# Square roots of the normalisations' variances on GpSimd instead of ScalarE

## The diff under test

The square root in the normalisation stage becomes a GpSimd instruction that raises the shifted variance to the power one half, with a tile of constants 0.5 set once at the start. GpSimd now has a program in every normalisation stage; in the two before the LoRA layers it runs behind the copy that GpSimd already made there. ScalarE's wait and its square root in this stage are gone. The Newton step stays, and the square roots inside the rotary attention's operand stage (L528) stay on ScalarE.

```diff
--- before.py
+++ after.py
@@ -150,6 +150,7 @@
         @block.vector
         def _(dve):
             dve.memset(core.twos[:, :], 2.0)
+            dve.memset(core.half[:, :], 0.5)
 
     loaded.passed(16 * len(loads))
 
@@ -212,8 +213,12 @@
                     begin(sp)
                 sp.wait_ge(loaded.sem, loaded.at(16 * len(loads)))
 
-        if meanwhile:
-            block.gpsimd(meanwhile)
+        @block.gpsimd
+        def _(pool):
+            if meanwhile:
+                meanwhile(pool)
+            pool.wait_ge(variance_step.sem, variance_step.at(1))
+            pool.tensor_tensor(root[:, :], variance[:, :], core.half[:, 0:TILES], ALU.pow).then_inc(root_ready.sem, 1)
 
         @block.vector
         def _(dve):
@@ -251,8 +256,6 @@
 
         @block.scalar
         def _(act):
-            act.wait_ge(variance_step.sem, variance_step.at(1))
-            act.activation(root[:, :], variance[:, :], ACT.Sqrt).then_inc(root_ready.sem, 1)
             if token_major is None:
                 for c in range(CHUNKS):
                     act.wait_ge(turned.sem, turned.at(c + 1))
@@ -2229,6 +2232,7 @@
         core.masks_swapped = sb("masks_swapped", [P, MASKS_W], BF16)
         core.ident = field(core.const, CONST, "ident")
         core.twos = sb("twos", [P, P])
+        core.half = sb("half", [P, TILES])
         x_view = x_in.rearrange("b (t p) d -> p (b t) d", p=P)
         out_view = out.rearrange("b (t p) d -> p (b t) d", p=P)
```

## The program it belongs to

```python
def _layernorm(x, axis=-1, eps=1e-05):
    m = jnp.mean(x, axis=axis, keepdims=True)
    v = jnp.var(x, axis=axis, keepdims=True)
    return (x - m) / jnp.sqrt(v + eps)

x = x + _L0_attn_a_ref(_layernorm(x, axis=-1), ...)   # rotary attention, keys normalised again by head
x = x + _L0_ffn_ref(_layernorm(x, axis=-1), ...)      # experts chosen by a sigmoid router
x = x + _L0_attn_b_ref(_layernorm(x, axis=-1), ...)   # attention over pairs, with a second normalisation
x = x + _L0_ffn_ref(_layernorm(x, axis=-1), ...)
x = x + _L1_attn_a_ref(_layernorm(x, axis=-1), ...)   # gated recurrence: gelu and sigmoid
x = x + _L1_ffn_ref(_layernorm(x, axis=-1), ...)      # LoRA experts, softmax gate
x = x + _L1_attn_b_ref(_layernorm(x, axis=-1), ...)   # attention with linear biases
x = x + _L1_ffn_ref(_layernorm(x, axis=-1), ...)
```

## Baseline

| what | value |
|---|---|
| time, median of 3 runs | 1146.63 us (1145.69 to 1149.26) |
| the profiled execution's own time | 1148.71 us |
| its span in the profile | 1147.0 us |
| TensorE matmuls busy | 954.5 us (83%) |
| VectorE busy | 706.5 us (62%) |
| ScalarE busy | 592.7 us (52%) |
| GpSimd busy | 129.1 us (11%) |
| ScalarE table loads | 17, of 1.283 us each |

### Profiler output for the unedited kernel

How to read it: one execution, slowest core, us unless ns; L and a number is a source line. 1 busy time by engine, 2 the same in 40 slices (tenths; PEclk the granted TensorE clock), 3 DMA queues, 4 the chain that set the end, 5 groups by cost and what they waited for, 6 DMA issues and landing times. The chain is left out here.

```text
span 1147.0 us, 18855 instructions
## 1 busy us (share of the span) xinstructions
PE 954.5 (83%) x6682; PEld 488.8 (43%) x6682; DVE 706.5 (62%) x1572; ACT 592.7 (52%) x1111; POOL 129.1 (11%) x236
## 2 busy tenths in 40 slices
PE   4326999999969993899799787995589999996998
PEld 2212333333237772556577544553233333323554
DVE  4968899997054456476544664334889999704332
ACT  1222478878735763332377543334176777883333
POOL 0130112221100000000000010002121222211000
PEclk9655799999897997799699887998579999999799
DMA  3031111100010002000100001003511110001000
GB/s 97 28 115 51 35 52 30 30 2 2 1 56 1 0 1 92 1 0 1 55 1 0 10 1 34 0 0 95 135 29 30 58 30 3 3 1 33 1 10 27
DMA packets 22563, 33.03 MB, mean 29 GB/s; under 512 B 5824, under 2 KB 14400, under 8 KB 22080
## 3 DMA queue, kind: packets, MB, share of 16 engines
q1 hardware_dynamic: 22488, 32.04, 9.4%
HBM read 24.29 MB, written 7.34 MB: 28 GB/s over the span
## 5 line engine op out<-in xcount | busy, mean ns | idle before, releaser
L1150 ACT ACTIVATE probs<-score_ps 128x512 f32<-128x512 f32 (+2 forms) x640 | 308.8, 575 | 80.7 <-PE score_ps L1039 79.6
L1110 DVE TENSOR_REDUCE negmax<-side_ps 128x2 f32<-128x1024 f32 (+3 forms) x256 | 285.5, 1169 | 20.4 <-PE side_ps L1014 19.3
L1039 PE MATMUL score_ps<-q_stack,k_stack 54*128 54x512 bf16 (+3 forms) x768 | 172.1, 347 | 7.2 <-ACT probs L1150 3.0
L1062 PE MATMUL sums_ps<-probs,v_tok 128*9 128x512 f32 (+3 forms) x1536 | 164.0, 508 | 0.8 <-ACT sums L1140 0.5
L1014 PE MATMUL side_ps<-k_stack,q_stack 54*128 54x512 bf16 (+3 forms) x768 | 140.1, 368 | 10.2 <-DVE negmax L1110 8.4
L1505 DVE SCALAR_TENSOR_TENSOR x<-out_ps,share,x 128x128 f32 x256 | 72.1, 345 | 86.0 <-PE out_ps L1430 82.7
L1430 PEld LDWEIGHTS out_ps<-moe,square 128*128 128x128 f32 x768 | 100.2, 192 | 44.2 <-issue 42.4
L1178 POOL TENSOR_SCALAR_AFFINE_SELECT probs<-probs 128x512 f32<-128x512 f32 (+1 forms) x120 | 78.1, 665 | 279.0 <-ACT probs L1150 270.5
L1419 PE MATMUL hidden_ps<-xT,moe 128*128 (+1 forms) x192 | 101.5, 615 | 0.2
L1430 PE MATMUL out_ps<-moe,square 128*128 128x128 f32 x768 | 100.6, 275 | 0.0
L1039 PEld LDWEIGHTS score_ps<-q_stack,k_stack 54*128 54x128 bf16 x768 | 55.5, 96 | 99.1 <-ACT probs L1150 78.0
(11 more groups left out here) (201 smaller groups left out, 1185.7 us busy)
## 6 DMA issues: line engine op xcount, KB each, us to landing
moe<-w_moe SPq DMA_DIRECT2D x2, 1540.0 KB, 6.9
parts_rot<-parts SPq DMA_DIRECT2D x4, 768.0 KB, 3.7
parts_ali<-parts SPq DMA_DIRECT2D x4, 768.0 KB, 5.7
w_pair<-w_pair SPq DMA_DIRECT2D x1, 2561.0 KB, 8.8
w_lora<-w_lora SPq DMA_DIRECT2D x2, 906.0 KB, 4.8
q_stack<-parts_rot SPq DMA_DIRECT2D x16, 96.0 KB
k_stack<-parts_rot SPq DMA_DIRECT2D x16, 96.0 KB
q_stack<-parts_ali SPq DMA_DIRECT2D x16, 96.0 KB
```

Source lines behind the costliest of these rows:

```text
L1039: last = pe.matmul(score_slot(m)[:, at:at + b - a], k_stack[own(s), first + kt * P:first + (kt + 1) * P], q_stack[own(s), first + a:first ...
L1062: last = pe.matmul(sums_ps[j * SLOT:j * SLOT + DH + 1, a - half * CW:b - half * CW], v_tok[:, g * GROUP + j, kt, :], probs[:, (g * N + i) ...
L1110: last = dve.tensor_reduce(negmax[:, :, pair, first:first + step * (len(segments) - 1) + 1:step], bank[:, :, 0:len(segments) * n_keys * P] ...
L1150: act.activation(probs[:, u % PROBS_RING, j, 0:w], score_slot(m)[:, 0:w], ACT.Exp).then_inc(exp_done.sem, 1)
```

## Timing with the edit

Change in run time: +1.7%.

The changed kernel took 1168.8 us (median of 4 runs, 1167.55 to 1170.4), the kernel before beside it 1147.95 us (median of 4, 1145.69 to 1155.87). The medians are 20.9 us apart. The ratio, formed from the single runs and not from the medians, is 1.0166, with a 95% interval of 1.0134 to 1.0198: about 19 us slower. The profiled execution of the changed kernel took 1167.55 us, its span is 1165.8 us against 1147.0.

The account below looks back on a forecast made before the run. The prediction took the normalisation chain, with TensorE idle, as the bound: 1.2 us more per root, by nine 10.7 us, less 1.3 us for an open table load, 9 us slower: 1156 us, between 1146 and 1190.

Parts of the forecast that it names:

- The chain has no other work beside it: In nine normalisations, variance to first transpose runs alone with TensorE idle; 1.2 us more per root, by nine 10.7 us.
- a loop of 30 to 50 times an add: GpSimd's power on 128x16, estimated without any row showing one: 1.4 us against the root's 0.216 us.
- The table load ahead of the root is hidden: In the normalisation, the 1.28 us load starts with the stage and ends before the variance is ready; removing it gains nothing.
- the loads that the prediction called hidden at the router and the adapters: Loads at stage starts, after 0.3 to 0.5 us idle; ScalarE then waits 11.5 us for logits or scores anyway.
- The load at the second attention's first exponentials: Comes behind a wait for the scores, so open; should go, taking up to 1.3 us off the time.

## Review

### Why the prediction was wrong

The forecast was 1156 us, 9 us slower than before, and the measured time is 1168.8 us. The direction and the place were right, the size was short by more than half.

**The main cause is the duration of GpSimd's power on 128x16: 2.90 us in each of nine normalisations, where ScalarE's square root took 0.216 us.** It stands alone on a chain (variance, root, reciprocal, scaling, first transpose) beside which TensorE has nothing to do, and VectorE's wait for the root rose from 2.5 to 27.2 us. With the power replaced by a multiplication on the same engine, in the same place and with the same table loads left out, the instruction took 0.223 us and the kernel 1151.08 us against 1149.57 for the kernel before on that chip (ratio 1.0008, 0.9985 to 1.003): the loss was gone within that interval. With a second power on the chain it took 1201.11 us against 1169.34.

Below, a stretch is the time from one normalisation's variance to the next. There are nine; the two with the long attentions differ by several us between executions (one, the rotary attention, took 328.48 and 331.64 us in two executions of the changed kernel), the other seven summed to 545.36 and 545.38 us in the same two.

- *The chain has no other work beside it, so what the root costs more is paid nine times.* Right in its place, but one of the nine was not paid in full: the pair attention's first normalisation waited for its weights anyway (below). Of the 24.7 us of added wait 18.8 showed in the profiled spans and about 19 in the ratio.
- *The power costs a loop of 30 to 50 times an add for each of 16 columns, 0.03 x 40 + 0.2 = 1.4 us.* This is the step that failed. Measured are 0.40 us fixed and 0.156 us for each column, 0.40 + 16 x 0.156 = 2.90 us. The slope of the plain two-operand instruction in the kernel before (a subtraction; the prediction calls it an add) is 0.0018 us a column ((0.247 - 0.219) / 16); the prediction took 0.03 us for the 16 columns and multiplied it by 40, while the power's 16 columns cost 16 x 0.156 = 2.5 us, about 90 times as much, and the fixed part was twice the one assumed. By 2.90 us in place of 1.4 the sum would have been 9 x 2.7 - 1.3 = 23 us and the time 1170 us. The Trainium skill, on the page GPSIMD Engine Reference, section 3.1 (Elementwise — side-by-side cycle accounting), gives 4497 ns for an add of 2048 fp32 columns, which is an estimate of 2.2 ns a column at most. The slope of the plain two-operand form in the kernel before, 1.8 ns, is in the same region; the power's 156 ns is not.
- *The table load ahead of the root is hidden.* Right. A kernel that kept the power on the chain but had ScalarE take the root too, so that all 17 loads were back, took 1.017 of the kernel before, the changed one 1.0166, and the seven stretches outside the long attentions summed to 545.34 us against 545.36. The same holds for the loads that the prediction called hidden at the router and the adapters, of which the router's two stayed and one of the adapters' two went.
- *The load at the second attention's first exponentials is open and falls away, for up to 1.3 us.* It was and it did; what its absence gave is hidden by the scatter of that attention. Before, ScalarE at that place:

```profile
830.88 1.28 ACT L1150 ACT_TABLE_LOAD   x1 [25.08 <-PE score_ps L1039]
832.17 4.10 ACT L1150 ACTIVATE probs<-score_ps 128x512 f32<-128x512 f32 x8
```

and after:

```profile
848.33 1.57 ACT L1153 ACTIVATE probs<-score_ps 128x512 f32<-128x512 f32 x3 [25.14 <-PE score_ps L1042]
```

But the prediction counted one side only. The square root in the rotary operand stage used to find its table loaded by the normalisation before it. Now it has to load it. Before:

```profile
32.16 0.20 DVE L163 TENSOR_SCALAR shifted<-var 128x64 f32<-128x64 f32 x1
32.46 0.26 ACT L528 ACTIVATE root<-shifted 128x64 f32<-128x64 f32 x1 [12.19 <-DVE shifted L163]
32.74 0.55 DVE L166 RECIPROCAL rstd<-root 128x64 f32<-128x64 f32 x1 [0.39 <-ACT root L528]
```

and after:

```profile
34.98 0.20 DVE L164 TENSOR_SCALAR shifted<-var 128x64 f32<-128x64 f32 x1
35.26 1.28 ACT L531 ACT_TABLE_LOAD   x1 [12.07 <-DVE shifted L164]
36.55 0.26 ACT L531 ACTIVATE root<-shifted 128x64 f32<-128x64 f32 x1
36.84 0.55 DVE L167 RECIPROCAL rstd<-root 128x64 f32<-128x64 f32 x1 [1.67 <-ACT root L531]
```

The load begins only when the variance is there, and VectorE's wait grows from 0.39 to 1.67 us; over the four roots of this stage it grows from 1.4 to 2.6 us. Why this load waits for the variance, where the one in the normalisation started with the stage, isn't shown. The code has one difference: the square root in the normalisation waits for one semaphore, the first one here for two. So one open load went and another came, and the 1.3 us that the prediction took off had a cost of the same size against them. On the price of a load the Trainium skill, on the page ScalarE: Activation LUTs, section What ACT_TABLE_LOAD costs, states about 1283 ns and adds a drain of about 1380 ns. The 1283 ns are in every trace here; a drain is not: at the second attention the load ends at 832.16 and the exponentials begin at 832.17, and at the rotary root above VectorE's wait grew by 1.28 us and no more.

- *Not foreseen: a wait that takes up part of the delay, and TensorE's clock.* In the pair attention's first normalisation the stage had been held 1.86 us at its end until the weights had landed; with the longer root only 0.32 us of that gap were left, so 1.5 us cost nothing. Elsewhere TensorE's granted clock after the longer pause moved the stretches both ways. In the first LoRA layer it cost 2.2 us above the wait. Windows of 5 us each, from 5 us behind the start of the variance on, before (us, TensorE's busy us and instructions, granted clock, DMA share, GB/s):

```profile
695.27:700.27 5.00, 4.07 (x28) 0.84 0.00 2
700.27:705.27 5.00, 5.00 (x19) 0.50 0.00 0
705.27:710.27 5.00, 3.90 (x9) 0.81 0.00 0
```

and after:

```profile
704.92:709.92 5.00, 3.99 (x16) 0.50 0.00 0
709.92:714.92 5.00, 4.07 (x20) 0.50 0.00 0
714.92:719.92 5.00, 5.00 (x18) 0.50 0.00 0
719.92:724.92 5.00, 4.21 (x9) 0.74 0.00 0
```

Before, TensorE had the full clock, 2.4 GHz, for part of the stretch behind the transposes and came back to it in the third window shown; after, it stayed at half, 1.2 GHz, throughout the first three. In the recurrence it went the other way. The same windows there, before:

```profile
658.75:663.75 5.00, 4.07 (x11) 0.50 0.00 0
663.75:668.75 5.00, 5.00 (x10) 0.76 0.00 0
668.75:673.75 5.00, 5.00 (x13) 1.00 0.00 2
```

and after:

```profile
667.20:672.20 5.00, 3.97 (x16) 0.59 0.00 0
672.20:677.20 5.00, 4.62 (x11) 1.00 0.00 0
```

The longer idle time was followed by an earlier rise to the full clock, TensorE was busy 24.47 us in place of 26.95 for its 84 matmuls, and of 2.7 us of wait only 1.2 were left. The four profiled executions with one power on the chain show these two stretches within 0.15 us of each other (93.27 to 93.28 us and 37.70 to 37.84 us), so this is no scatter between runs. With two powers the LoRA stretch grew by only 0.8 us more, to 94.10 us, at a mean granted clock of 0.90 against 0.87. The seven stretches outside the attentions grew by 15.7 us in all where their wait grew by 19.2 (7/9 of 24.7): 1.5 of the difference are the weights. The other 2 go with the clock: for the same matmuls TensorE was busy 2.8 us less in these stretches, 2.4 of it in the first experts (97.59 against 95.21 us), whose stretch grew by only 0.23 us. But this gain needs no power: with the multiplication in its place the first experts were already down to 103.36 us from 105.56, with TensorE busy 95.46 us, and the seven to 527.78 us from 529.68. From there the power added 17.6 us for 18.8 us of wait (7/9 of 24.2, as VectorE's wait rose from 3.0 to 27.2), with 1.8 us hidden behind the weights; the second power added 20.2 us for 20.8. So outside the attentions a longer root is paid nearly at its length, but for the weights, and a small shift of the start can give or take 2 us through the clock. The two long attentions grew by 2.9 us for 5.5 us of wait, but the rotary attention alone took from 327.09 us in the kernel before to 336.74 with the multiplication, so this part can't be booked.

Left open: whether the second power raised the second attention's time through the clock (287.21 us, where executions with one power took 278.96 to 284.13), and why GpSimd's power costs what it does for a column. No run has the power on VectorE.

### What to carry to other kernels

An operation that no row of the profile shows has no price until it is measured: one probe off the chain, at two or three widths, gives its fixed cost and its cost a column, and where the chain has no other work beside it this decides the change. Table loads are worth moving only where one ends a wait; here nine fewer changed nothing in the time that could be measured, and one of those taken away reappeared further on, in the open, since the next function of that table had lived off it.

### What the runs showed of the hardware that was not expected

GpSimd's power of fp32, with exponent 0.5, takes 0.40 us and 0.156 us a column (0.556, 1.647 and 2.898 us for 1, 8 and 16 columns), at 16 columns the same within 15 ns in all nine normalisations. Handing the step to GpSimd is cheap in itself: with a multiplication of 0.223 us VectorE waited 3.0 us over nine roots, against 2.5 us for ScalarE's square roots of 0.216 us.

A delay on the chain did not always show at its length: 24.7 us of added wait gave about 19 us, the next 26.7 us gave about 32, each ratio with an interval of some us. In the seven stretches outside the two long attentions the sums are closer, 15.7 us for 19.2 and 20.2 for 20.8. After a longer pause TensorE's granted clock rose earlier in the recurrence (busy 24.47 us against 26.95) and later in the first LoRA layer (80.47 us against 77.90), and both stretches came out within 0.15 us in all four profiled executions with one power on the chain.
